# Rows spread by ones times diagonals, offsets by groups of tiles, earlier row stores, semaphores cleared by five engines

## The diff under test

- `clear_semaphores`: the list is divided among five engines.
- `count_and_project`: the columns of heads 0 and 1 are stored as soon as the head is done, ahead of any spread; head 3's low part of W1 is formed by GpSimd (from a copy that ScalarE scales) in place of VectorE.
- `edge_maxima`: the row is made on chip. VectorE multiplies the identity by the column (a diagonal matrix per tile), TensorE multiplies ones by it, ScalarE copies the three banks to the row. The maxima and offsets are finished in groups of 4, 4 and 2 tiles. In m2 the offsets are spread by diagonals too (groups 0 and 1 by GpSimd, group 2 by VectorE); in m1 the transposes go by groups. In both, VectorE makes the first mask (two tiles) and ScalarE the other four. No DMA is left in it.

```diff
 def clear_semaphores(nc):
+    fifth = [State.used[i::5] for i in range(5)]
...
-            for sem in State.used:
+            for sem in fifth[0]:
                 pool.sem_clear(sem)
+        @block.vector
+        def _(dve):
+            for sem in fifth[1]:
+                dve.sem_clear(sem)
...
@@ count_and_project, sync
                 for i, vector in enumerate((att_src, att_dst)):
                     sp.dma_start(att[:, j % 2, i, :], vector[j:j + 1, :].to_broadcast([P, cols])
                                  ).then_inc(att_loaded[j % 2], 16)
+                if j >= 2:
+                    store_column(nc, sp, attention[:, :, j - 2], spread_dram[j - 2:j - 1, :], row_stored[j - 2])
             for j in range(heads - 1):
-                sp.wait_ge(event_done, at[unit_of(j, NT - 1)] + 1)
-                store_column(nc, sp, attention[:, :, j], spread_dram[j:j + 1, :], row_stored[j])
+                if j == 2:
+                    sp.wait_ge(event_done, at[unit_of(j, NT - 1)] + 1)
+                    store_column(nc, sp, attention[:, :, j], spread_dram[j:j + 1, :], row_stored[j])
@@ count_and_project, gpsimd
+            def subtract(j, scaled):
+                pool.wait_ge(w_scaled, scaled)
+                for k in range(kc):
+                    ins = pool.tensor_tensor(w_lo(j)[:, k, :], w32[:, k, :], w_hi(j)[:, k, :], ALU.subtract)
+                ins.then_inc(w_lo_ready, 1)
+            subtract(0, 1)
...
+            subtract(heads - 1, 2)
@@ count_and_project, scalar, split(j)
+                if j == heads - 1:
+                    act.wait_ge(w_hi_ready, j + 1)
+                    act.activation(w32[:, :, :], w32[:, :, :], ACT.Copy, scale=WSCALE).then_inc(w_scaled, 1)
@@ count_and_project, vector
-                if j + 1 < heads and t == SPLIT_AT[j]:
+                if j + 2 < heads and t == SPLIT_AT[j]:
                     split(j + 1)
@@ edge_maxima
+        TILES = [(0, 4), (4, 8), (8, NT)]
+        by_diag = offsets_b is not None
...
+        def spread_rest(eng, g):
+            a, b = TILES[g]
+            eng.wait_ge(rest_ready, 2 * (g + 1))
+            for i in range(2):
+                ins = eng.tensor_tensor(rest_diag[:, i, a:b, :], s.ident[:, :].unsqueeze(1).to_broadcast([P, b - a, P]),
+                                        rest[:, a:b, i:i + 1].to_broadcast([P, b - a, P]), ALU.mult)
+            ins.then_inc(rest_diag_made[g], 1)
         @block.vector
         def _(dve):
+            for g, (a, b) in enumerate(TILES):
+                dve.tensor_tensor(diag[:, a:b, :], s.ident[:, :].unsqueeze(1).to_broadcast([P, b - a, P]),
+                                  attention[:, a:b, first:heads].to_broadcast([P, b - a, P]), ALU.mult
+                                  ).then_inc(diag_made, 1)
...
+            dve.wait_ge(row_copied, 3)
+            for g, (a, b) in enumerate(TILES):
+                for t in range(a, b):
+                    dve.wait_ge(mask_turned, t + 1)
...
+                dve.wait_ge(tile_done, b)
+                dest = attention[:, a:b, heads:2 * heads]
+                dve.tensor_tensor(maximum[:, a:b, :], greatest[:, a:b, 0:heads], dest, ALU.add).then_inc(maximum_ready, 1)
...
+            if by_diag:
+                spread_rest(dve, 2)
+        @block.gpsimd
+        def _(pool):
+            if by_diag:
+                for g in range(2):
+                    spread_rest(pool, g)
         @block.tensor
         def _(pe):
+            def rest_rows(g):
+                a, b = TILES[g]
+                if by_diag:
+                    pe.wait_ge(rest_diag_made[g], 1)
+                    pe.wait_ge(row_copied, 3)
+                    if g == 2:
+                        pe.wait_ge(rest_copied, 2)
+                    for i in range(2):
+                        for t in range(a, b):
+                            ins = pe.matmul(rest_bank(g, i)[:, (t - a) * P:(t - a + 1) * P], s.ones[:, :],
+                                            rest_diag[:, i, t, :], start=True, stop=True)
+                else:
...
+            for g, (a, b) in enumerate(TILES):
+                pe.wait_ge(diag_made, g + 1)
+                for t in range(a, b):
+                    ins = pe.matmul(row_bank(g)[:, (t - a) * P:(t - a + 1) * P], s.ones[:, :], diag[:, t, :],
+                                    start=True, stop=True)
+                ins.then_inc(row_spread, 1)
+            for t in range(NT):
+                turn(t)
+                if t == 5:
+                    rest_rows(0)
+            rest_rows(1)
+            rest_rows(2)
@@ edge_maxima, scalar
+            make_mask(2)
+            for g in range(3):
+                act.wait_ge(row_spread, g + 1)
+                act.activation(att_b[:, columns(g)], row_bank(g), ACT.Copy).then_inc(row_copied, 1)
+            for t in range(4, NT, 2):
+                make_mask(t)
+            for g in range(3):
+                copy_rest(g)
```

More of the change, by code:

```diff
@@ L91, in _ @@
         def _(pool):
-            for sem in State.used:
+            for sem in fifth[0]:
                 pool.sem_clear(sem)
+        @block.vector
+        def _(dve):
+            for sem in fifth[1]:
+                dve.sem_clear(sem)
+        @block.scalar
+        def _(act):
+            for sem in fifth[2]:
+                act.sem_clear(sem)
+        @block.tensor
+        def _(pe):
+            for sem in fifth[3]:
+                pe.sem_clear(sem)
+        @block.sync
+        def _(sp):
+            for sem in fifth[4]:
+                sp.sem_clear(sem)
     State.used.clear()
@@ L1017, in _, with edge_maxima @@
                     maxima_job(number[job])
-def edge_maxima(nc, s, tag, first, heads, attention, source02, spread_dram, greatest, barrier, offsets, offsets_b=None):
+def edge_maxima(nc, s, tag, first, heads, attention, source02, greatest, barrier, offsets, offsets_b=None):
     with ExitStack() as scope:
@@ L1031, in edge_maxima @@
         mask_t = sb("mask_t", [P, NT, N], BF16)
-        att_b = s.x1[:, :, :].rearrange("p t d -> p (t d)")[:, 0:NPAD]
+        x_flat = s.x1[:, :, :].rearrange("p t d -> p (t d)")
+        att_b = x_flat[:, 0:NPAD]
+        rest_diag = x_flat[:, NPAD:3 * NPAD].rearrange("p (i t n) -> p i t n", i=2, t=NT)
         shifted = sb("shifted", [P, NPAD], F32)
+        diag = shifted[:, :].rearrange("p (t n) -> p t n", t=NT)
         maximum = sb("maximum", [P, NT, heads], F32)
         rest = sb("rest", [P, NT, 8], F32)
-        dve_step = sem("dve_step")
+        diag_made = sem("diag_made")
@@ L1037, in edge_maxima @@
+        row_spread = sem("row_spread")
+        row_copied = sem("row_copied")
+        zeroed = sem("zeroed")
+        first_mask = sem("first_mask")
         mask_ready = sem("mask_ready")
-        row_stored = sem("row_stored")
-        row_spread = sem("row_spread")
         mask_turned = sem("mask_turned")
         tile_done = sem("tile_done")
+        maximum_ready = sem("maximum_ready")
         rest_ready = sem("rest_ready")
+        rest_diag_made = [sem(f"rest_diag_made{g}") for g in range(3)]
@@ L1043, in edge_maxima @@
         rest_turned = sem("rest_turned")
[L1044 to L1048, removed]
+        rest_copied = sem("rest_copied")
+        TILES = [(0, 4), (4, 8), (8, NT)]
         assert first == heads - 1
+        by_diag = offsets_b is not None
         block = scope.enter_context(nc.Block())
[L1052 to L1065, removed]
@@ new lines, in columns, with rest_bank, row_bank @@
+        def columns(g):
+            return slice(TILES[g][0] * P, TILES[g][1] * P)
+        def rest_bank(g, i):
+            k = TILES[g][1] - TILES[g][0]
+            if g == 2:
+                return s.ps[0][:, i * k * P:(i + 1) * k * P]
+            return s.ps[2 * g + i][:, 0:k * P]
+        def row_bank(g):
+            return s.ps[g][:, 0:(TILES[g][1] - TILES[g][0]) * P]
+        def spread_rest(eng, g):
[5 more added lines that the diff above has]
+            ins.then_inc(rest_diag_made[g], 1)
@@ L1085, in _ @@
+            dve.tensor_scalar(mask_t[:, :, 0:2 * P], s.CT[:, :, 0:2 * P], 0.0, -NO_EDGE, ALU.is_equal, ALU.mult
+                              ).then_inc(first_mask, 1)
             dve.memset(greatest[:, :, first:heads], 0.0)
             dve.memset(rest[:, :, :], 0.0)
[L1087 to L1107, removed]
@@ L1108, in _ @@
-            dve.scalar_tensor_tensor(out=pairs[:, :, 0:heads, 1], in0=dest, scalar=SLOPE, in1=maximum[:, :, :],
-                                     op0=ALU.mult, op1=ALU.subtract).then_inc(rest_ready, 1)
+            dve.tensor_scalar(source02[:, :, 0:heads], attention[:, :, 0:heads], SLOPE, None, ALU.mult
+                              ).then_inc(zeroed, 1)
+            dve.wait_ge(zeroed, 1)
+            dve.wait_ge(row_copied, 3)
+            for g, (a, b) in enumerate(TILES):
+                for t in range(a, b):
+                    dve.wait_ge(mask_turned, t + 1)
+                    r = rows(t)
+                    if t >= 1:
```

(58 more changed lines are left out.)

## The computation

```python
def _gat_layer(x, src, dst, W, a_src, a_dst, bias, concat):
    h = (x @ W).reshape(N, H, C)
    al_s = jnp.einsum('nhc,hc->nh', h, a_src)
    al_d = jnp.einsum('nhc,hc->nh', h, a_dst)
    e = jax.nn.leaky_relu(al_s[src] + al_d[dst], NEG_SLOPE)
    m = jax.ops.segment_max(e, dst, num_segments=N)
    ex = jnp.exp(e - m[dst])
    denom = jax.ops.segment_sum(ex, dst, num_segments=N)
    alpha = ex / (denom[dst] + 1e-16)
    out = jax.ops.segment_sum(h[src] * alpha[:, :, None], dst, num_segments=N)
...
h = jax.nn.elu(_gat_layer(x, src, dst, W1, att_src1, att_dst1, b1, concat=True))
out = _gat_layer(h, src, dst, W2, att_src2, att_dst2, b2, concat=False)
```

## The kernel as it stood

| what | us |
|---|---|
| median of 3 runs (lowest, highest) | 2193.21 (2191.62, 2198.3) |
| the profiled execution's own time; its span | 2197.21; 2195.0 |
| TensorE, VectorE, ScalarE, GpSimd busy | 1740.5, 1312.8, 1069.8, 650.4 |
| block m1: first and last instruction of VectorE | 322.93 to 354.21 |
| block m2: first instruction of VectorE; first of ScalarE after the block | 883.63; 942.37 |
| clears by GpSimd before m2 and before the mixture | 98 and 78 |
| idle time of VectorE over each of the two | 7.81 and 6.36 |

### One profiled run, no edit

The page is one execution under the profiler, slowest core; times in us unless marked ns, Lnnn a source line. Parts: engine busy times, 40 slices in busy tenths (PEclk is TensorE's granted clock), DMA queues, the critical chain, the costliest instruction groups (busy, mean ns, idle before and its releaser), DMA issues. The chain is left out here.

```text
span 2195.0 us, 31802 instructions
## 1 busy us (share of the span) xinstructions
PE 1740.5 (79%) x11666; PEld 980.8 (45%) x11667; DVE 1312.8 (60%) x2332; ACT 1069.8 (49%) x1879; POOL 650.4 (30%) x732
## 2 busy tenths in 40 slices
PE   4889584999996999269658998989899973348992
PEld 2444242555553565135325544445454442325661
DVE  8787765777773311386356768686867545536324
ACT  4774244777773200055414666666666912435430
POOL 7894001533341000043211424242424502520003
PEclk9999795999998999589779999999999987569996
DMA  4011001001113520040240000000000012178436
GB/s 153 1 39 51 12 13 34 16 32 32 32 33 97 171 73 1 12 130 37 90 146 23 23 1 23 1 23 1 8 1 1 1 44 79 56 258 276 163 109 232
DMA packets 89592, 138.79 MB, mean 63 GB/s; under 512 B 19702, under 2 KB 60150, under 8 KB 89440
## 3 DMA queue, kind: packets, MB, share of 16 engines
q1 hardware_dynamic: 83456, 110.36, 15.5%
q0 software_dynamic: 5984, 26.39, 3.6%
HBM read 89.85 MB, written 46.87 MB: 62 GB/s over the span
## 5 line engine op out<-in xcount | busy, mean ns | idle before, releaser
L2051 POOL TENSOR_TENSOR a_p_lo<-a_work,a_p_hi 128x416 f16<-128x416 f32 (+3 forms) x220 | 216.6, 1009 | 436.0 <-ACT a_p_hi L2117 436.0
L1244 POOL TENSOR_TENSOR x<-g_work,g_p_hi 128x416 f16<-128x416 f32 (+1 forms) x120 | 122.2, 1038 | 347.1 <-ACT g_p_hi L1238 346.4
L2163 DVE TENSOR_REDUCE a_maxima<-bank 128x1 f32<-128x418 f32 (+3 forms) x360 | 195.9, 585 | 26.9 <-PE bank L2252 24.1
L2108 ACT ACTIVATE a_work<-bank 128x416 f32<-128x416 f32 (+2 forms) x360 | 165.8, 513 | 50.1 <-PE bank L2274 49.1
L2117 ACT ACTIVATE a_p_hi<-a_work 128x832 f16<-128x832 f32 (+2 forms) x180 | 161.6, 898 | 5.2
L74 PE MATMUL bank<-g_p_hi,h_hi 128*128 128x416 f16 (+1 forms) x480 | 163.4, 340 | 0.0
L76 PE MATMUL bank<-g_p_hi,h_lo 128*128 128x416 f16 (+1 forms) x480 | 162.9, 339 | 0.0
L75 PE MATMUL bank<-x,h_hi 128*128 128x416 f16 (+1 forms) x480 | 162.8, 339 | 0.0
L396 POOL TENSOR_SCALAR h_hi<-e_iota,e_table 125x128 f16<-125x128 f16 x240 | 153.9, 660 | 11.9 <-PE bank L607 11.9
L2252 PE MATMUL bank<-a_k,a_q 128*128 128x418 f16 (+3 forms) x360 | 110.5, 353 | 54.6 <-DVE a_k L2151 27.2
L2273 PE MATMUL bank<-a_q,a_k 128*128 128x416 f16 (+2 forms) x360 | 124.7, 346 | 8.4 <-DVE a_q L2167 8.4
(11 more groups left out here) (357 smaller groups left out, 4715.8 us busy)
## 6 DMA issues: line engine op xcount, KB each, us to landing
x_w<-in_L_ffn_W SPq DMA_DIRECT2D x48, 384.0 KB, 4.2
slot_rows<-a_stack SPq DMA_DIRECT2D x2, 5184.0 KB, 23.7
x_row<-slot_rows SPq DMA_DIRECT2D x27, 384.0 KB, 3.6
slot_out<-x_y SPq DMA_DIRECT2D x27, 384.0 KB, 2.5
qkv_w<-in_L_ffn_Wqkv SPq DMA_DIRECT2D x18, 384.0 KB, 3.6
p_w<-in_L_gnn_W SPq DMA_DIRECT2D x4, 1536.0 KB, 6.7
w<-in_L_gnn_W SPq DMA_DIRECT2D x16, 384.0 KB, 5.7
p_x_hi<-hidden_hi POOLq DMA_DIRECT2D x4, 1024.0 KB, 7.8
```

The lines of the kernel that those rows point to most:

```text
L1244: ins = pool.tensor_tensor(self.lo[:, u % 2, k + i, 0:w], work[:, i, :], self.hi[:, u % 2, k + i, 0:w], ALU.subtract)
L2051: ins = pool.tensor_tensor(p_lo[0:r, n % RING, hd, 0:w], work[0:r, n % RING, hd, 0:w], p_hi[0:r, n % RING, hd, 0:w], ALU.subtract)
L2108: ins = act.activation(work[0:r, n % RING, hd, 0:w], s.ps[2 * (n % 2) + hd][0:r, 0:w], ACT.Exp, scale=scale)
L2163: ins = dve.tensor_reduce(maxima[0:rows(t), hd * NT + t, g:g + 1], bank[0:rows(t), 0:w], AX.X, ALU.max)
```

## On the chip

The edit saved 2.4% of the run time.

The kernel takes 2141.39 us (median of 4 runs, 2138.92 to 2145.6) against 2195.76 (4 runs, 2191.62 to 2198.64): ratio 0.9756, 95% interval 0.973 to 0.9782, so 54.4 us less. The profiled executions differ by 58.3 us (spans 2195.0 and 2136.7).

What follows compares the result with a forecast made beforehand. All engines wait in four places for DRAM trips or semaphore clears, so gains lie on the path: 15, 9.5, 31 and 10 us, together 65, give 2128; 2131 us allows for uncounted latencies between engines, range 2115 to 2148.

Steps and rivals of the forecast that it cites:

- four places: Where engines wait for a row or column through DRAM, or for semaphore clears, with nothing else queued: together 65 us.
- the projection: Projection stage: storing the second row earlier saves about 12.7 us, head 3's split leaving VectorE 3.35; 15 us counted.
- the clears: Two semaphore clearings holding every engine 7.81 and 6.36 us: a fifth of each leaves some 2 and 1.5; 10 us.
- the second block: Second edge maxima: first wait shrinks about 11 us, stores and spreads at the end from 25.3 to about 5; 31 us.
- its two terms: Projection: second row landing near 218 us, not 230.5, about 12.7 us; head 3's split off VectorE, 3.35 us.
- The first block: First edge maxima: VectorE's 14.04 us idle becomes about 5 us to the first reduction; 9.5 us gained.
- What the forecast feared: Whole kernel: shorter pauses cost TensorE granted clock, 4% over 1740.5 us busy, 70 us, giving 2198; slower had chance 0.015.

## Looking back

### Why the prediction was right, and where a term was mis-sized

The forecast was 2131 us, 62 less than before; the medians differ by 54.4, and 2141 lies in the range that was given, 2115 to 2148. Its reason was that in four places the engines that set the time stand waiting for a column to pass through DRAM or for semaphores to be cleared, so that what a place gains the kernel gains. The runs bear that out where a place was put back: the two blocks of edge maxima grew by 36.5 us together and the kernel by 35.8, the projection by 11.3 and the kernel by 11.4. For the clears it is read from the rows alone.

**The main cause: the trips through DRAM in the two blocks of edge maxima** (the first for layer 1's last head, the second for layer 2). With both blocks put back alone, and everything else of the change kept, the kernel took 2177.22 us, which is 35.8 of the 54.4 us. The blocks are 10.0 and 25.3 us shorter after the change, and 10.9 and 25.6 longer again when put back. Within the second, the offsets' trip weighs most: with only that through DRAM again, the block went from 33.41 to 48.97 us. The new row at this block's start gave 10.0 (from its first VectorE row to its first reduction, 15.3 us before, 5.4 after); that is read from the rows, as no run put the row back alone. The masks' move to ScalarE and the groups of tiles, which were put back with the blocks, weigh little: with only the offsets through DRAM again, the second block's stretch from the first reduction to the last offsets took 17.3 us, against 18.1 before the change.

**The projection** was put at 15 us and gave 14.9. With the old order of stores alone the stage was 11.3 us longer and the kernel took 2152.78 us. The forecast had VectorE's wait for the second head's row shrink by 12.7; it shrank by 10.5, since that row's spread landed some 7.7 us after its issue (about 215.4 to 223.2), where before the change it had taken 4.6 (225.95 to 230.55). Behind the wait the stage is 4.4 us shorter (92.4 to 88.0), where the split moved from VectorE to GpSimd accounts for 3.35; what the last 1 us is stays open. So the sum came out closer than its two terms. No instruction in the trace waits for GpSimd's 6.7 us of that split.

**The first block** was put at 9.5 us and gave 10.0, and here the closeness is luck. The forecast took all 9.5 from the block's start, with about 5 us to the first reduction, and had the small operations of the groups and a shorter end cancel out. It took 6.6 us to the first reduction, as the ten fp32 matmuls that make the row took 4.63 us and not the 2.29 of ten transposes: 7.6 gained. The groups' small operations cost 0.6 in between, and the end gave 3.0 (from the last offsets to the next stage 11.0 us before, 8.1 after).

**The mis-sized term is the second block**: 31 us forecast, 25.3 measured. The forecast added 11 us at the start and 20.3 at the end (25.3 to about 5) and put nothing for the middle. Measured are 10.0 at the start, 18.6 at the end (6.8 us are left), and a loss of 3.2 in the middle, from the first reduction to the last offsets (18.1 us before, 21.3 after). Two steps failed, the length of the end and the wait that was left out in the middle, and both go back mostly to one price. The only price that the forecast had for a matmul of ones by a diagonal was that of ten fp32 transposes in 2.29 us, 0.23 each. A true fp32 matmul of 128x128 by 128x128 shows as two matmul instructions and took 0.47 us (3.79 for eight) at the same granted clock, 0.50, the 1.2 GHz level. In the middle, the first group's eight stand before a mask in TensorE's queue, and VectorE waits 4.10 us where the forecast had no wait. At the end, the second group's eight and, behind their copies, the third group's four (3.78 and 2.05 us) make the 6.8 us. At the forecast's price eight would take 1.8 us and four 0.9, so the wait would be about 2 us shorter and the end about 3: an estimate from these rows, and 5 of the 5.7 us that are missing. With these diagonals in fp16 eight matmuls took 1.04 us, the wait fell to 1.35, the end to 2.6 and the block to 26.8 us, 31.9 less than before the change, while GpSimd's part stayed as long. So the shortfall was these matmuls' time on TensorE, not GpSimd or the signals between engines. The Trainium skill says, in "FP8 and Floating Point Precision", section "TensorE Precision Notes", that true fp32 makes four passes through the array. The trace is near it: 3.79 to 1.04 is a factor of 3.6, on instructions counted as two per matmul.

**The clears** were put at 10 us and gave 8.6 (7.99 to 3.25 and 6.87 to 3.05 us); no run put them back. The forecast took a fifth of each wait to be left, some 2 and 1.5 us, as if each engine cleared at GpSimd's pace. Before, GpSimd's 98 clears stand from 876.0 to 883.2 us, about 75 ns each. After, its 21 in the first place take from 854.1 to 855.5, but TensorE's 20 from 854.2 to 856.5, about 0.12 us each, and the next block starts at 856.9. So TensorE's share sets what is left, 2.3 of the 3.25 us, and the rest lies ahead of the first clear and behind the last.

**What the forecast feared**, that TensorE would be granted 4% less clock when it rests less (the 4% stood on no row), did not come: the mean clock is 0.918 after and 0.899 before, and the two blocks, at 0.50 throughout before, show 0.66 and 0.65.

The five stages give 58.7 us, the medians 54.4, with an interval of 48 to 59. Stretches whose work the change hardly touches vary by several us between executions: in these six traces the counting of the edges, some 200 us at the start, ends between 203.5 and 207.0, and the mixture takes 352.7 to 360.8. A difference of 4 us is inside that.

### What to carry to other kernels

Where the engines that set the time all stand in one wait, a step moved from DRAM to the chip gave its whole length less what replaced it (here 25.3 us became 6.8), and the wait is read from one row. Price the replacement by a row of the same operation: a transpose is not a matmul, and fp32 is not fp16. When work is divided among engines, price it by the slowest of them. And look at what stands behind the new work in its engine's queue: work put early to fill a gap is on the path when the next engine's input is queued behind it.

### What the runs showed of the hardware that was not expected

- A column of 1250 numbers, 5 KB, takes 9.4 us from its store's first issue to the issue of the spread that waits for it (322.85 to 332.23 before the change), and 11.3 in layer 2 (883.57 to 894.86). With two columns in a row, 12.2 us pass after the last store's issue in the kernel before (918.72 to 930.89), and 14.7 where only the offsets go through DRAM again.

```profile
322.85 0.36 SPq L635 DMA_DIRECT2D spread_rows<-attention  x1
...
332.23 0.34 SPq L1056 DMA_DIRECT2D x<-spread_rows  x1
```

- Packets under 512 B fell by 5183 (19702 to 14519) when four such columns were no longer stored, 1296 for each, as if each number travelled alone. The Trainium skill has that rule in "DMA: Bandwidth & Descriptors", section "Rules for kernel authors": a non-contiguous last dimension becomes one descriptor per element.
- An fp32 matmul shows as two instructions and took 3.6 times what the same matmul in fp16 took, both at a granted clock of 0.50 (eight in 3.79 and in 1.04 us).
- A semaphore clear costs GpSimd about 75 ns in a row of them, though the instruction shows as 44, and TensorE about 0.12 us, though it shows as 56.
